# Decoder layer on one core: key/value columns in the query product, and a column-tiled last product of the cross attention

**Profile.** One profiled execution on the slowest core, in us unless ns is written; L12 is line 12 of the kernel. 1 busy time (PEld: TensorE's weight loads), 2 busy tenths in 40 slices (PEclk: granted clock), 3 DMA queues, 4 the chain that ended last, 5 costly groups with the idle time before them and its releaser, 6 DMA issues.

```text
span 525.0 us, 8723 instructions
## 1 busy us (share of the span) xinstructions
PE 488.6 (93%) x3160; PEld 351.1 (67%) x3160; DVE 375.5 (72%) x792; ACT 277.4 (53%) x548; POOL 173.6 (33%) x178
## 2 busy tenths in 40 slices
PE   1889999999999999999999999999998999899793
PEld 1546466778567775687858686777685858668471
DVE  2773899767768857878687877877867695777423
ACT  3375647666426754465555754566446546645120
POOL 0132266721426322361154303440251134124311
PEclk9999999999999999999999999999999999999998
DMA  8930100160010111001020002000300010000000
GB/s 243 353 104 21 61 21 1 44 218 2 1 60 1 44 39 40 21 1 62 1 61 0 1 22 82 0 1 1 99 3 22 0 41 2 0 2 20 2 20 21
DMA packets 12524, 22.83 MB, mean 43 GB/s; under 512 B 2497, under 2 KB 2881, under 8 KB 12353
## 3 DMA queue, kind: packets, MB, share of 16 engines
q1 hardware_dynamic: 12480, 22.27, 13.9%
HBM read 20.17 MB, written 2.10 MB: 42 GB/s over the span
## 4 chain that ended last, share of the span: by engine, by line
PE 85%; DVE 6%; ACT 2%; issue 2%; POOL 2%; SPq 2%; DMA 1%; POOLq 0%; DVEq 0%; ACTq 0%
PE bank L523 56%; PE bank L531 16%; PE bank L672 5%; PE bank L602 3%; PE bank L624 2%; PE bank L596 1%; PE bank L679 1%; DMA zb_sb<-in_xwout_t 1%; POOL orstd L1362 1%; DVE x L832 1%; DVE xs L816 1%; DVE smax L901 1%; DVE norms L821 1%; DVE prob L906 1%; DVE kneg L939 0%
## 5 line engine op out<-in xcount | busy, mean ns | idle before, releaser
L1357 POOL TENSOR_TENSOR e_sb<-e_sb,qrec 128x512 f32<-128x512 f32 x64 | 67.6, 1059 | 135.1 <-DVE qrec L970 135.1
L531 PE MATMUL bank<-tab,e_sb 128*128 128x128 f32 x512 | 78.0, 275 | 2.6 <-ACT ekt L1106 1.9
L531 PEld LDWEIGHTS bank<-tab,e_sb 128*128 128x128 f32 x512 | 60.4, 142 | 24.5 <-issue 15.3
L953 DVE TENSOR_REDUCE qmax<-bank 128x8 f32<-128x512 f32 x64 | 43.9, 686 | 36.2 <-PE bank L523 35.4
L523 PEld LDWEIGHTS bank<-mt,eqt 128*128 128x128 f32 x512 | 62.7, 192 | 4.5 <-issue 2.8
L523 PE MATMUL bank<-mt,eqt 128*128 128x64 f32 x512 | 63.6, 272 | 0.2 <-ACT eqt L1106 0.2
L1205 ACT ACTIVATE e_sb<-bank,kneg 128x512 f32<-128x512 f32 x64 | 43.9, 686 | 35.1 <-DVE kneg L939 30.9
L1106 ACT ACTIVATE eqt<-bank 128x512 f32<-128x512 f32 x64 | 38.0, 594 | 44.9 <-PE bank L531 27.0
L939 DVE TENSOR_REDUCE kneg<-bank 128x1 f32<-128x512 f32 x64 | 43.9, 685 | 24.5 <-PE bank L523 24.0
L523 PE MATMUL bank<-down_sb,cw 128*128 128x512 f32 x128 | 60.2, 599 | 0.0
L1222 ACT ACTIVATE e_sb<-e_sb 128x512 f32<-128x512 f32 x64 | 40.0, 628 | 33.5 <-DVE e_sb L961 33.4
(11 more groups left out here) (137 smaller groups left out, 989.9 us busy)
## 6 DMA issues: line engine op xcount, KB each, us to landing
c<-in_ctx SPq DMA_DIRECT2D x16, 256.0 KB, 4.4
xt_in<-in_xt SPq DMA_DIRECT2D x8, 256.0 KB, 2.8
ct<-in_ctx_t SPq DMA_DIRECT2D x8, 256.0 KB, 2.7
x_in<-in_x SPq DMA_DIRECT2D x8, 256.0 KB, 2.7
down_sb<-in_up_w SPq DMA_DIRECT2D x4, 512.0 KB, 9.4
down_sb<-in_down_w SPq DMA_DIRECT2D x1, 2048.0 KB, 9.6
out<-cw SPq DMA_DIRECT2D x8, 256.0 KB, 2.0
cw<-in_wq SPq DMA_DIRECT2D x4, 256.0 KB, 4.7
```

The costliest lines, as they stand in the source:

```text
L531: ins = pe.transpose(o[:, j * P:(j + 1) * P], src[:, j * P:(j + 1) * P], ident)
L953: dve.tensor_reduce(qmax[:, v, :], heads(B0[:]), ALONG_FREE, ALU.max).then_inc(u_max.sem, 1)
L1357: pool.tensor_tensor(w, w, qrec[:, v, :, None].broadcast_to([P, XH, XD]), ALU.mult)\
```

**Starting point.**

| | before |
|---|---|
| time, median of 3 runs (lowest to highest) | 528.2 us (527.93 to 531.86) |
| profiled execution: its time, its span | 526.84 us, 525.0 us |
| granted TensorE clock, share of full | 0.996 |
| TensorE busy (matmuls) | 488.6 us, 93% |
| VectorE, ScalarE, GpSimd busy | 375.5, 277.4, 173.6 us |
| chain that ended last, TensorE's share | 85% |
| longest waits of TensorE in all | 8.2 us for `xwk_lo` and 3.9 us for `wkv_sb` (once each), 3.8 us for `x` |
| turns of `e_sb`, 512 records | 78.0 us busy |
| bias product of `attend`, 8 records | 4.0 us busy |
| start of the last `attend` group | 486.92 us |
| start of the turn of x2 of the last pair | 496.88 us |

**Computes.**

```python
# self-attention: 32 heads of 16, one key and one value head
q = (x @ Wq).reshape(b, s, 32, 16);  kv = x @ Wkv;  k, v = kv[..., :16], kv[..., 16:]
...                                  # alibi bias, causal softmax, values
x = layernorm(x + out @ Wo)
# cross attention over channels: 8 heads of 64; x is read as (16, 64 channels, 512)
q = softmax(Wq x, over the 64 channels of a head) * 64 ** -0.5
k = softmax(Wk context, over the 512 positions);  v = Wv context
ctx = einsum('bhdn,bhen->bhde', k, v)
out = Wout einsum('bhde,bhdn->bhen', ctx, q) + b_out[None, :, None]
x = layernorm(x + (out - mean) * rsqrt(var + 1e-5) * g)     # mean, var over the 64 channels
# feed-forward: relu(x @ up)**2 @ down plus a routed latent product, layernorm, residual, layernorm
...
```

**Patch.**

- Wkv is put ahead of Wq on the host (544 columns). The product is made in two halves of 272 columns, on the split high and low parts, into banks A1 and A0; the separate float32 product with Wkv is gone.
- `attend` runs twice a pair instead of eight times: `mt` is the stationary operand (64 columns) and the turned queries move, 256 columns at once, one sequence on the upper and one on the lower half of the output partitions. The output has channels on the partitions. The bias is now added by ScalarE on the way out of the bank; the bias product is gone.
- For the norm the output is turned (`o_turn`), squared, scaled, and turned back (`o_return`).
- `x_in` and `zb_sb` are gone: x is loaded into its slot of `x1` and normalized in place, and `x2` takes the second residual. `eqt` holds four units for both sequences. The order of issue is laid anew.

```diff
-            def kv(p):
...
-                product(A1[:, 0:2 * HD], [(xt_in[:, k, :], wkv_sb[:, k, :]) for k in range(KC)], True, True)\
-                    .then_inc(kv_ps.sem, 1)
-
-            def query_product(p):
...
-                product(A0[:], [t for k in range(KC) for t in
-                                split(xt_hi[:, k, :], xt_lo[:, k, :], wq_hi[:, k, :], wq_lo[:, k, :])],
-                        True, True).then_inc(q_ps.sem, 1)
+            def project_in(p, half):
+                if half == 0:
+                    if p == 0:
+                        pe.wait_ge(lo_a, KC)
+                    xt_l.wait(pe, p, 1)
+                    pt_done.wait(pe, p, 0)
+                else:
+                    z_done.wait(pe, p, 0)
+                cols = slice(half * QH, (half + 1) * QH)
+                product((A1, A0)[half][:, 0:QH], [t for k in range(KC) for t in
+                                                  split(xt_hi[:, k, :], xt_lo[:, k, :], wq_hi[:, k, cols],
+                                                        wq_lo[:, k, cols])], True, True).then_inc(q_ps.sem, 1)
...
-            def attend(p, v):
-                n, b = divmod(v, 2)
-                if v == 0:
-                    if p == 0:
-                        pe.wait_ge(tab_r, 2)
+            def attend(p, m):
+
+                if m == 0:
                     mt_done.wait(pe, p, 1)
-                    pe.matmul(B2[:], two_rows[:], bias_r[:, 1, :], start=True, stop=False)
-                eqt_done.wait(pe, p, v + 1)
-                product(B2[:, v * SEQ:(v + 1) * SEQ], [(eqt[:, v % 2, blk * P:(blk + 1) * P], mt[:, blk, b, :])
-                                                       for blk in range(KC)], False, v == UNITS - 1)\
-                    .then_inc(o_ps.sem, 1)
+                eqt_done.wait(pe, p, 4 * m + 4)
+                for blk in range(KC):
+                    for b in range(2):
+                        ins = pe.matmul(B2[b * SEQ:(b + 1) * SEQ, m * 2 * P:(m + 1) * 2 * P], mt[:, blk, b, :],
+                                        eqt[:, b, blk].rearrange("p n t -> p (n t)"), start=blk == 0,
+                                        stop=blk == KC - 1)
+                ins.then_inc(o_ps.sem, 1)
 
             def o_turn(p):
+                o_add.wait(pe, p, 1)
+                turn(B2, o_sb).then_inc(ot_ps.sem, 1)
+
+            def o_return(p):
                 o_nrm.wait(pe, p, 1)
-                turn(B2, tctx).then_inc(ot_ps.sem, 1)
+                turn(B2, o_sb).then_inc(or_ps.sem, 1)
...
             def load_x(p):
-                x1_done.wait(sp, p, 0)
-                sp.dma_start(x_in[:], x[p]).then_inc(x_load.sem, 16)
+                zb_done.wait(sp, p - 1, 0)
+                xs_l.wait(sp, p - 1, 0)
+                sp.dma_start(x1[:, p % 2, :], x[p]).then_inc(x_load.sem, 16)
...
             def residual_a(p):
                 y_ps.wait(dve, p, 1)
                 x_load.wait(dve, p, 16)
-                dve.tensor_tensor(x_in[:], A0[:], x_in[:], ALU.add).then_inc(z_done.sem, 1)
+                dve.tensor_tensor(x1[:, p % 2, :], A0[:], x1[:, p % 2, :], ALU.add).then_inc(z_done.sem, 1)
...
             def query_turned(p, v):
+                n, b = divmod(v, 2)
                 eqt_ps.wait(act, p, v + 1)
-                o_ps.wait(act, p, v - 1)
-                copy(eqt[:, v % 2, :], B1[:]).then_inc(eqt_done.sem, 1)
+                o_ps.wait(act, p, v // 4)
+                copy(eqt[:, b, :, n % 2, :], B1[:].rearrange("p (k t) -> p k t", k=KC)).then_inc(eqt_done.sem, 1)
+
+            def output_bias(p):
+                if p == 0:
+                    act.wait_ge(b_col, 1)
+                o_ps.wait(act, p, 2)
+                act.activation(o_sb[:], B2[:], ACT.Identity, bias=bcol[:, 0:1]).then_inc(o_add.sem, 1)
```

More of the change, by code:

```diff
@@ L30 @@
 EB = 3
-BOUT = 96
+QW = DM + 2 * HD
+QH = QW // 2
 HEAD_OF = [[8 * (2 * (g // 2) + i // HQ) + HQ * (g % 2) + i % HQ for i in range(HG)] for g in range(GROUPS)]
@@ L46 @@
+        "load_c": [[1], [386], [582], [1153], [2116], [2666], [3223], [3343]],
+        "load_ct": [[91], [1293], [1769], [2312], [2665], [3344], [3757], [4127]],
+        "load_x": [[92], [385], [1014], [1566], [2114], [2664], [3221], [3756]],
+        "late_loads": [[384, 1094]],
+        "store": [[2115], [2640], [3222], [3758], [4126], [4649], [4800], [4956]],
     },
     "pe": {
-        "kv": [[34], [377], [643], [916], [1360], [1657], [2194], [2754]],
-        "keys": [[127, 166, 216, 246, 285, 323, 361, 420], [875, 902, 942, 982, 1020, 1046, 1075, 1116], [1561,
[3 rows of a table removed]
@@ L63 @@
[L63 to L70, removed]
@@ L86 @@
[L86 to L93, removed]
@@ L94 @@
[L94 to L96 removed]
+        "project_in": [[91, 106], [384, 400], [585, 645], [962, 1053], [1523, 1609], [2108, 2159], [2620, 2706],
+            [3159, 3260]],
+        "k_turn": [[126], [415], [635], [1035], [1643], [2193], [2666], [3205]],
+        "q_turn": [[136], [422], [667], [1092], [1645], [2194], [2731], [3294]],
@@ new lines @@
+        "keys": [[140, 171, 211, 249, 275, 416, 453, 495], [866, 893, 919, 948, 977, 1004, 1039, 1069], [1442,
[3 rows of a table added]
+        "scores": [[151, 183], [436, 475], [681, 749], [1125, 1219], [1682, 1735], [2254, 2316], [2773, 2831],
+            [3322, 3380]],
+        "keys_turn": [[167, 220, 280, 309, 426, 491, 531, 641], [944, 957, 1009, 1030, 1048, 1073, 1101, 1141],
[3 rows of a table added]
+        "prob_turn": [[227, 241, 295, 305], [500, 522, 560, 565], [780, 815, 883, 898], [1283, 1304, 1426,
+            1438], [1818, 1899, 1997, 2037], [2372, 2448, 2530, 2550], [2884, 2936, 3064, 3090], [3472, 3616,
+            3692, 3714]],
@@ new lines @@
+        "vout": [[255]],
+        "values": [[286, 318], [554, 579], [877, 912], [1453, 1511], [2012, 2060], [2535, 2575], [3029, 3104],
+            [3702, 3727]],
+        "project": [[332, 349], [600, 618], [981, 1013], [1552, 1579], [2076, 2128], [2649, 2676], [3183, 3229],
+            [3750, 3785]],
+        "fold": [[367, 457, 504, 535, 789, 849]],
+        "queries": [[570, 636, 660, 698, 744, 784, 810, 840], [1096, 1120, 1173, 1214, 1261, 1313, 1339, 1382],
[3 rows of a table added]
+        "queries_turn": [[672, 740, 775, 806, 844, 871, 887, 906], [1210, 1235, 1309, 1335, 1399, 1434, 1447,
[4 rows of a table added]
@@ new lines @@
+        "context": [[704], [1345], [1829], [2382], [2972], [3504], [3986], [4442]],
+        "combine": [[765], [1389], [1879], [2429], [3019], [3551], [4033], [4489]],
+        "attend": [[821, 925], [1407, 1474], [1904, 2018], [2454, 2556], [3045, 3126], [3571, 3660], [4080,
+            4146], [4529, 4596]],
+        "o_turn": [[953], [1501], [2050], [2585], [3154], [3688], [4174], [4622]],
+        "o_return": [[1000], [1548], [2100], [2640], [3206], [3740], [4226], [4669]],
+        "x2_turn": [[1044], [1596], [2150], [2693], [3250], [3780], [4267], [4708]],
@@ new lines @@
+        "routing": [[1078, 1105], [1629, 1658], [2174, 2198], [2739, 2754], [3275, 3303], [3811, 3825], [4288,
+            4312], [4729, 4744]],
+        "hidden": [[1145, 1178], [1707, 1760], [2218, 2280], [2798, 2851], [3343, 3409], [3845, 3877], [4331,
+            4364], [4758, 4786]],
+        "hidden_turn": [[1205, 1239], [1751, 1865], [2332, 2346], [2847, 2905], [3400, 3561], [3914, 3918],
+            [4418, 4587], [4814, 4823]],
+        "shared": [[1244, 1265, 1287, 1318], [1797, 1932, 1958, 1980], [2350, 2482, 2508, 2594], [2888, 2914,
+            2945, 3068], [3446, 3476, 3595, 3630], [3932, 3958, 4052, 4178], [4626, 4644, 4673, 4691], [4828,
+            4845, 4863, 4880]],
@@ L111 @@
[L111 to L119, removed]
@@ new lines @@
+        "split_xw": [[126, 267]],
+        "key_max": [[147, 194, 227, 255, 322, 423, 472, 551], [876, 900, 926, 955, 985, 1013, 1051, 1075],
[3 rows of a table added]
+        "score_max": [[167, 181, 200, 220], [453, 466, 493, 521], [700, 719, 772, 779], [1157, 1178, 1258,
+            1264], [1699, 1705, 1791, 1843], [2271, 2299, 2386, 2413], [2795, 2821, 2865, 2893], [3342, 3371,
+            3465, 3541]],
+        "score_sub": [[175, 188, 234, 261], [460, 486, 509, 528], [713, 731, 811, 823], [1171, 1190, 1289,
+            1311], [1723, 1729, 1825, 1953], [2305, 2311, 2419, 2478], [2802, 2840, 2925, 2968], [3354, 3383,
+            3492, 3630]],
@@ new lines @@
+        "prob_sum": [[206, 214, 273, 282], [478, 500, 534, 542], [738, 759, 835, 870], [1210, 1277, 1337, 1379],
+            [1747, 1797, 1920, 1975], [2336, 2406, 2471, 2522], [2827, 2871, 2962, 3052], [3403, 3424, 3607,
+            3669]],
+        "prob_rec": [[213, 226, 281, 289], [485, 507, 541, 550], [745, 778, 847, 882], [1251, 1284, 1358, 1387],
+            [1769, 1862, 1972, 1982], [2349, 2431, 2484, 2529], [2846, 2906, 3038, 3064], [3410, 3436, 3642,
+            3680]],
+        "vout_mean": [[290, 382]],
@@ new lines @@
```

(183 more changed lines are left out.)

188 lines of the change are left out of this document (44 added, 144 removed), and 104 rows, old and new, of the table WHEN.

**Forecast.** TensorE was taken to bound the kernel, busy for 488.6 of 525.0 us. Terms summed to -41 us busy, counted as -33 us occupied; with 12 us given back, 528 - 33 + 12 = 507 us, range 495 to 518.

**Outcome.** Run time went down by 3.3%.

The changed kernel takes 511.21 us (median of 4 runs, 510.64 to 511.83) against 528.07 us before (median of 4 runs). The ratio of the means is 0.9667, 95% interval 0.9619 to 0.9714, so 3.3% less time. The profiled execution has a span of 510.0 us, 15.0 us less than before.

The account below looks back on a forecast made before the run.

Parts of the forecast that it names:

- The attend product: Cross attention's 512 records of 64 columns, 63.6 us busy; in the context product's form, 29.2 us, so about -34 us.
- The merge of the key and value columns: Projection: separate key/value product (9.4 us) goes; merged product costs 3.0 us a pair against 2.87 us, +1 us in all.
- The extra turn: Cross attention's output: second turn adds 32 records, +5 us; with the biased copy and handovers, +3 us in the last pair.
- What was given back: 12 us returned for the longer cross-attention end, the wait for four turned units and the load of x.
- late load of x into the shared buffer: Load waits for cross attention of two pairs before; stalls TensorE some 4 us for each of six pairs, about 526 us.
- the wait for four turned units: Attend product now waits for four turned units at once; no size of its own, part of the 12 us given back.
- The longer end: Cross attention's end gains a biased copy of 0.6 us and a turn of 0.6 us, with handovers: +3 us.

**Why the prediction was right.**

The forecast was 507 us with a range of 495 to 518 us; the kernel took 511.21 us.

**Main cause.** The cross attention's last product, 64 float32 matmul records a pair with only 64 moving columns each, cost TensorE its time for many short records. With the operands swapped and two 64-column tiles side by side it took 30.2 us instead of 55.6 us from start to start (from one group's start to the next one's, waits left out). That is 109 ns a record for 512 records of 64 columns, and 118 ns a record for 256 records of 256 columns: half as many records, each about as dear. What holds a short record at 109 ns, its weight load or something else, no run tells apart. With the old product put back alone the kernel took 538.65 us in the median of four executions, 27.4 us more than the changed kernel. Two of the four had a lower mean TensorE clock (0.981 and 0.982 of full speed, against 0.996) and took about 5 us longer for it; the two others took 535.27 and 536.45 us, so the shape itself is worth 24 to 25 us. That is more than the whole net gain of 17 us.

The Trainium skill, "TensorEngine Tiling (Array Packing)", section Performance Considerations, names this move for a moving side of at most 64 columns: swap the stationary and the streaming side and tile the columns by two. Its section Overview gives up to twice the speed for a dimension of at most 64. This trace agrees: 55.6 / 30.2 is 1.84.

**The terms.**

- *The attend product was put at -34 us, from busy times.* Start to start it was -25.4 us. This is the term that was mis-sized: busy times of a group that is cut into many short pieces include the end of each piece, which its neighbour overlaps (63.6 us busy against 55.6 us from start to start). The forecast knew that and took 8 us off its sum of 41 us; the measured sum of all terms is -29.1 us, against the 33 us that it counted.
- *The merge of the key and value columns was put at -9.4 + 1 us.* Start to start it was -8.4 + 3.6 us. Of the 3.6 us, 1.1 us are the first pair, whose 24 records mostly run 0.227 us apart (5.5 us, against 4.4 us of the query product before); the other seven pairs took 3.2 us each on average against 2.9 us, where the forecast had 3.0. Within a steady stretch the records were 0.125 us apart, as the forecast had it; in six of the pairs the two halves stand apart, and each begins anew. With the columns apart again the kernel took 519.37 us, 8.2 us more, close to the 8.4 us that were forecast. But the products themselves explain 4.6 us of it, and a lower clock near the end about 1.5 us in the profiled execution, so that agreement is partly luck.
- *The extra turn was put at +5 us of TensorE and +3 us at the end.* Start to start it was +3.9 us; without the turn and its copy the kernel took 507.58 us, 3.6 us less. Of the 3 us at the end 1.2 us showed: from the start of the last attend group to the end it is 39.3 us (470.68 to 510.0) against 38.1 us before.

**What was given back.** The forecast gave back 12 us, and named a late load of x into the shared buffer as the strongest way to no gain. The size was about right: TensorE's other groups take 4.5 us more (29.1 less 24.6) and its idle time grew by 9.6 us, 14 us in all. That is luck in part, because of the three causes that the forecast named only the wait for four turned units has a price of some size, 4.1 us. The longer end made 1.2 us, and the load had no part in it: with a buffer of its own for x the kernel took 510.69 us. What the trace shows instead is spread over the span. TensorE's idle time by stretches, worked out from the busy time in windows of the two traces: 2.6 us more in the first 50 us, 3.1 us more from 50 to 400 us, and 3.8 us more from there to the end. At the end the turns of the queries have no product between them and wait about 0.8 us each for ScalarE's copy; those waits for `eqt` rose from 0.7 to 4.8 us in all. They come from gathering four units and not from the faster product: with the old product gathered in the same way the turns waited 6.1 us for `eqt`, and with all the old work and one unit at a time the trace shows no wait of a turn for `eqt`.

With all the old work in the new order of issue the kernel took 548.16 us, 21 us more than the kernel before, and 540.42 us when its attend product was issued one unit at a time. So the new order brings nothing of the gain. In the second of these runs TensorE was idle for 8.5 us more than in the kernel before, close to the 9.6 us of the changed kernel, which points to the new order and buffers, and not to the work taken away, for much of the idle time. But an order laid for other work need not suit the old one, so the 13 us that are left do not measure what it costs the new kernel; which entries of it cost them is open. The price of the dropped bias product (2.75 us start to start) was not measured alone.

**What to carry to other kernels.**

When TensorE is busy all the way, price a product by the distance of its starts in a steady stretch, and not by its busy time: here that is 25 us against 34 us. Turning round a float32 product whose moving side is 64 columns paid here even though its output had to be turned once more: 24 to 25 us against 3.6 us. Gathering several units into one product takes away what stood between two dependent steps and covered another engine's copy, so look at what will stand there instead.

**What the runs showed of the hardware that was not expected.**

- With four units at a time, whichever form the product has, the turns of the last pair wait three times in a row for about 0.8 us. With the old product put back alone the granted clock then stood at 0.50 from 494 to 502 us, its lower level of 1.2 GHz; the longest single wait ahead of it was 0.84 us. Two of the four executions of that same kernel kept a mean clock of 0.996. With the key and value columns apart and the new product the clock was 0.50 from 475.8 to 479.2 us, after waits of 0.85, 0.78 and 0.78 us. In the kernel after, with the same three waits, the row of the stretch shows 1.00. So these waits can come before a fall of the clock, but what decides it is not shown.

```profile
470.00:490.00 20.00, 16.68 (x84) 10.56 (x83) 8.97 (x22) 3.92 (x7) 3.89 (x4) 1.00 0.04 14
```

- At the start of the kernel after, records of 272 columns begin 0.227 us apart from 11.65 us on. From 17.03 us on the next start is 0.13 us away, near the 0.125 us of a steady stretch:

```profile
16.58 0.43 PE L525 MATMUL bank<-wq_hi,xt_hi 128*128 128x272 f32 x1
16.80 0.40 PE L525 MATMUL bank<-wq_lo,xt_hi 128*128 128x272 f32 x1
17.03 0.30 PE L525 MATMUL bank<-wq_hi,xt_lo 128*128 128x272 f32 x1
17.16 0.27 PE L579 MATMUL bank<-tab,k_sb 128*128 128x128 f32 x1
```

The row of the first 50 us gives a granted clock of 1.00:

```profile
0.00:50.00 50.00, 31.66 (x220) 1.00 0.68 204
```

But the trace's record of the clock only begins at 17.03 us, with 1.00, and the row counts the time without a record as full speed. In the kernel before the record begins at 22.86 us, and there too the records of the query product go from 0.43 us to 0.23 us apart. So a 1.00 at the start of a span is no measurement. That TensorE ran at its lower level until then fits the spacing, which is 1.8 times as long, but no row shows it.
